# A six-block macaron network in float32 with eight expert routers: an order of steps of its own for each engine, padding moved out of the expert step, and smaller first transfers

**Trace summary.** The page is one execution under the profiler, slowest core; times in us unless marked ns, Lnnn a source line. Parts: engine busy times, 40 slices in busy tenths (PEclk is TensorE's granted clock), DMA queues, the critical chain, the costliest instruction groups (busy, mean ns, idle before and its releaser), DMA issues.

```text
span 333.5 us, 6912 instructions; the slowest of 8 cores (330.5 to 333.5 us)
## 1 busy us (share of the span) xinstructions
PE 318.5 (96%) x2561; PEld 251.4 (75%) x2561; DVE 209.8 (63%) x625; ACT 179.4 (54%) x384; POOL 99.3 (30%) x245
## 2 busy tenths in 40 slices
PE   5999998999899999999999999999999999999995
PEld 3899878998675445454898979998788686765795
DVE  3865685347788777336666765347868465574685
ACT  3545522265675465988827333262344758779621
POOL 4110238122201332445111109401356461650000
PEclk9999999999999999999999999999999699999999
DMA  6992000000000000000000000000000000000011
GB/s 137 339 299 102 1 0 3 2 0 1 2 0 2 0 3 0 2 0 2 2 1 2 2 0 2 1 3 0 2 1 0 2 0 3 2 0 3 2 32 34
DMA packets 2049, 8.25 MB, mean 25 GB/s; under 512 B 224, under 2 KB 992, under 8 KB 1760
## 3 DMA queue, kind: packets, MB, share of 16 engines
q1 hardware_dynamic: 2016, 7.81, 7.8%
HBM read 7.28 MB, written 0.52 MB: 23 GB/s over the span
## 4 chain that ended last, share of the span: by engine, by line
PE 81%; DVE 9%; ACT 4%; DMA 3%; issue 2%; SPq 0%; POOL 0%; DVEq 0%; ACTq 0%
PE psum L558 6%; PE psum L937 6%; PE psum L561 6%; PE psum L559 6%; PE psum L659 5%; PE psum L671 5%; PE psum L929 5%; PE psum L797 5%; PE psum L743 5%; PE psum L781 4%; PE psum L546 4%; PE psum L538 3%; PE psum L912 3%; DMA kT<-w_router_dram 3%; PE psum L698 3%; DVE hid L1652 2%
## 5 line engine op out<-in xcount | busy, mean ns | idle before, releaser
L1621 DVE TENSOR_REDUCE big_r<-psum 128x4 fp32r<-128x1024 f32 x32 | 38.0, 1222 | 15.5 <-PE psum L750 15.2
L1248 POOL TENSOR_TENSOR rstd<-var_eps,minus_half 128x2 f32<-128x2 f32 (+1 forms) x24 | 18.0, 754 | 89.1 <-DVE var_eps L1398 88.9
L937 PE MATMUL psum<-ones_r 128*128 128x512 f32 x113 | 40.8, 458 | 1.1 <-POOL warm_in L1210 1.1
L558 PE MATMUL psum<-big_r,rW_halves 128*128 128x256 f32 x128 | 37.1, 289 | 0.2 <-DVE rW_halves L1455 0.2
L559 PE MATMUL psum<-big_r,rW_halves 128*128 128x256 f32 x128 | 35.8, 279 | 0.0
L561 PE MATMUL psum<-big_r,rW_halves 128*128 128x256 f32 x128 | 35.7, 279 | 0.0
L1108 ACT ACTIVATE hid<-psum 128x1024 f32<-128x1024 f32 x24 | 24.6, 1027 | 3.2 <-PE psum L781 2.4
L937 PEld LDWEIGHTS psum<-ones_r 128*128 128x128 f32 x113 | 21.2, 209 | 5.3 <-issue 1.1
L558 PEld LDWEIGHTS psum<-big_r,rW_halves 128*128 128x128 f32 x128 | 24.1, 188 | 1.1 <-issue 0.8
L743 PE MATMUL psum<-kT_r,qT_r 128*128 128x512 f32 x64 | 22.8, 438 | 1.6 <-issue 1.0
L559 PEld LDWEIGHTS psum<-big_r,rW_halves 128*128 128x128 f32 x128 | 24.1, 188 | 0.0
(11 more groups left out here) (214 smaller groups left out, 801.2 us busy)
## 6 DMA issues: line engine op xcount, KB each, us to landing
w_expert<-w_expert_dram SPq DMA_DIRECT2D x2, 2048.0 KB, 18.2
kT<-w_router_dram SPq DMA_DIRECT2D x2, 512.0 KB, 8.9
qT<-w_quantised_dram SPq DMA_DIRECT2D x1, 576.0 KB, 21.7
w_dense<-w_dense_dram SPq DMA_DIRECT2D x1, 544.0 KB, 21.5
out_dram<-x SPq DMA_DIRECT2D x4, 128.0 KB, 2.5
x<-x_dram SPq DMA_DIRECT2D x1, 384.0 KB, 5.5
kT<-w_router_dram SPq DMA_DIRECT2D x1, 256.0 KB, 4.1
x<-x_dram SPq DMA_DIRECT2D x1, 128.0 KB, 2.4
```

Source lines behind the costliest of these rows:

```text
L558: pe.matmul(o, weights[0], high, start=start, stop=False)
L937: pe.matmul(out, ones_r[:, :], ones_r[:, None, :].to_broadcast([P, PSF // P, P]), start=True, stop=True, skip_group_check=True)
L1248: pool.tensor_tensor(rstd[s][:, 0:rows, :], var_eps[s][:, 0:rows, :], minus_half[:, 0:rows, :], ALU.pow) \
L1621: dve.tensor_reduce(qs[s][:, t, 4 * m:4 * m + 4, USED:USED + 1], cols("row_max", s, n, 0, 0, 2 * PSF).rearrange("p (g k) -> p g k", g=KV), ...
```

**Old kernel.**

| what | value |
|---|---|
| time, median of 3 runs | 334.58 us (334.53 to 335.76) |
| the profiled execution: its own time | 335.32 us |
| its span on the slowest core | 333.5 us (the cores: 330.5 to 333.5 us) |
| mean granted TensorE clock of that core | 0.988 |
| TensorE matmul busy | 318.5 us, 96% of the span, 2561 instructions |
| VectorE busy | 209.8 us, 63%, 625 instructions |
| ScalarE busy | 179.4 us, 54%, 384 instructions |
| GpSimd busy | 99.3 us, 30%, 245 instructions |
| chain that ended last, by engine | PE 81%, DVE 9%, ACT 4%, DMA 3%, issue 2% |
| the matmuls on ones (L937) | 113 of them, 40.8 us busy, mean 458 ns |

**Task.**

```python
def _L0_ffn_ref(x, ...):                       # routed experts
    h = relu(x @ rW1 + rb1); h = relu(h @ rW2 + rb2)           # 128 -> 512 -> 512
    scales = softmax(h @ rW3 + rb3)                            # 8 experts
    topk_scales, topk_experts = top_k(scales, 2)
    pos = exclusive cumulative count of earlier tokens with the same expert; keep = pos < 40
    dispatched[e, b, pos] = x
    hh = relu(dispatched @ eW1 + eb1)                          # 128 -> 512, per expert
    eout = hh @ eW2 + eb2                                      # 512 -> 128, per expert
    return sum over k of topk_scales * eout[e, b, pos] (0 where not kept)

def _L0_attn_ref(x, Wq, Wk, Wv, Wo):           # window of 128 to each side, 16 heads of 8, 4 kv heads
def _L1_attn_ref(x, ...):                      # q, k of unit length per head
    align = q . k
    modulation = (0.5 + 0.5 * tanh((align - 0.27) * 15)) * gate_q * gate_k
    return (modulation @ v) @ w_o + b_o
def _L1_ffn_ref(x, w_gate, w_up, w_down):      # integer weights / 127, hidden 384
    return (silu(x @ wg.T) * (x @ wu.T)) @ wd.T

x = x + 0.5 * _L0_ffn_ref(_layernorm(x), ...)
x = x + _L0_attn_ref(_layernorm(x), ...)
x = x + 0.5 * _L0_ffn_ref(_layernorm(x), ...)
x = x + 0.5 * _L1_ffn_ref(_layernorm(x), ...)
x = x + _L1_attn_ref(_layernorm(x), ...)
x = x + 0.5 * _L1_ffn_ref(_layernorm(x), ...)
```

**Modification.** The one merged list is replaced by four strings, one for each compute engine (ORDER), each with the streams' steps, the preparation of the weights, the expert pieces, the transposes of the shares and the padding as sequences of their own. The expert step becomes 11 pieces for each of the two rounds. Seven kinds of padding (and the adding of the output bias) become steps of GpSimd, placed by its string with waits of their own. The tile slotT moves from the memory of kT to that of qT, so that kT can be blanked as soon as the router weights have been split. The table EXTRA shrinks from 47 entries to four, and the matmuls on ones at the start go from 3 to 9; in all there are 19 of them instead of 113. The pack of small weights is split in two, the later part loaded behind the expert weights, and x comes in three transfers instead of two. In the diff below, lines that are only "..." mark what is left out: the same change of names in other places.

```diff
+FIRST_OF_REST, REST = 1, slice(2, 4)
 UNITS = NB * 8
 WIDE = 48
 SKEW = 2
+PIECES = E + SKEW + 1
...
-MERGE = (
-    ("0040303444310013002133213321121103100332020131220021223112322132"),
-    ("402002213021440201230132001300310310030110201011010011033130013313331223211221303213312330210223"
-     "1002103221113022320123021300233121123023120301021133321300233223232213122003122"),
-    ("103110103101011010030311203313310122113211130023110020320010222032003310321311230322133310002322"
-     "322303222312022320123232"),
-)
-
-AT_START = 3
-EXTRA = {("router1", 0, 0): 1, ("norm_t", 3, 0): 8, ("router2", 0, 0): 5, ("prefix", 2, 0): 2,
-         ("dispatch", 3, 0): 1, ("dispatch", 1, 0): 2, ("experts", 0, 0): 1, ("combine", 0, 0): 3,
-         ("norm_t", 2, 1): 2, ("qkv", 2, 0): 1, ("stack_t", 0, 0): 3, ("norm_t", 1, 1): 2,
-         ("row_max", 0, 1): 2, ("row_max", 0, 4): 2, ("stack_t", 1, 0): 4, ("window", 2, 1): 3,
-         ("norm_t", 0, 2): 1, ("router2", 0, 4): 1, ("prefix", 3, 1): 1, ("logits_sum", 2, 1): 1,
-         ("prefix", 2, 1): 1, ("experts", 0, 1): 3, ("slots", 0, 1): 1, ("combine", 3, 1): 1,
-         ("gate_up", 1, 0): 3, ("down", 0, 0): 4, ("qkv1", 1, 0): 2, ("slots", 2, 1): 2,
-         ("norm_t2", 0, 0): 6, ("norm_t", 3, 3): 3, ("gate_up", 3, 0): 4, ("down", 3, 0): 1,
-         ("split1", 1, 0): 1, ("stack1_t", 1, 0): 4, ("combine", 2, 1): 2, ("resonance", 1, 1): 2,
-         ("resonance", 1, 2): 1, ("split1", 0, 0): 2, ("norm_t", 2, 3): 4, ("resonance", 0, 1): 4,
-         ("resonance", 0, 3): 2, ("resonance", 2, 0): 1, ("project1", 1, 0): 1, ("resonance", 3, 7): 1,
-         ("norm_t", 3, 4): 6, ("gate_up", 1, 1): 1, ("down", 1, 1): 1}
+ORDER = {
+    "tensor": ("0010301030323332301101121032121232230212555555555556080217209031031000120023031002101101001103110202"
+               "1201133133311031331212322201302103301223322301223322310321030320132031213101231231302302322320212632"
+               "5555555555571081029211301030121323310210111111330111021000100020333003303303322332232102223222120231"
+               "032322"),
+    "scalar": ("5400441300100333233201131112222240033112255555555555608217009301122331200000300101111101113013203312"
+               "2332203223322310120033200113111332021333022222301632255555555557108291130012132311001111131003111120"
+               "000330020300033332233333222102222222103322"),
+    "gpsimd": ("0132b0c3aad120213ab0213ccbdd0000001111100011113332203223322133322232310022311c02aab1bbba301130203add"
+               "d32ccc2d1032"),
+    "vector": ("0040131004431230021133024333220011140033111222331222202135544555555555680070022229011113300013300203"
+               "0011111111222333333332222201000011110031100332330331122212331122113000033022233222632255155555555578"
+               "1100192012102110133023031231033121111111113020032000000000113323333333331200022222222221010333312022"
+               "310232322"),
+}
+
+AT_START = 9
+EXTRA = {("router2", 0, 0): 7, ("prefix", 3, 0): 1, ("dispatch", 2, 0): 1, ("resonance", 3, 4): 1}
...
+    "router1": ("rW1",), "small": ("rb1", "rb2", "rW3", "rb3"),
+    "later": ("eb1", "eb2", "gamma", "beta", "bo1"),
...
-PREPARE = (["split_router1", "split_router2", "split_router2", "small_router3"],
-           ["dequantise", "split_gate_up", "gains"], [])
+PREPARE = ["split_router1", "split_router2", "split_router2", "small_router3", "dequantise", "split_gate_up", "gains"]
+
+
+def pieces(i):
+
+    return ([2] if i < E else []) + (["a"] if i >= SKEW and (i - SKEW) % EG == 0 and i < E + SKEW else [])
+
+
+def hidden_use(k, e):
+
+    return "experts", 0, k * PIECES + e, 0
+
+
+def output_use(k, g):
+
+    i = g * EG + SKEW
+    return "experts", 0, k * PIECES + i, int(i < E)
...
-def schedule():
-
-    seen, out, stretches = {}, [], [[]]
-    for step in ROUND_STEPS:
-        if step == "experts":
-            stretches.append([])
-        else:
-            stretches[-1] += [step] * PARTS.get(step, 1)
-    for k, steps in enumerate(stretches):
-        if k:
-            out.append(("experts", 0, k - 1))
-            out += [("share_t", s, k - 1) for s in range(STREAMS)]
-        sequences = [steps] * STREAMS + [PREPARE[k]]
-        at = [0] * len(sequences)
-        for turn in MERGE[k]:
-            s = int(turn)
-            step = sequences[s][at[s]]
-            at[s] += 1
-            s = s % STREAMS
-            n = seen.get((step, s), 0)
-            seen[(step, s)] = n + 1
-            out.append((step, s, n))
-        assert at == [len(one) for one in sequences], at
+PADS = ["blank_keys", "pad_heads", "pad_values", "pad_keys1", "pad_values1", "pad_queries1", "add_bias"]
+def schedule(engine, names):
+
+    stream = [step for step in ROUND_STEPS if step in names and step not in ("experts", "share_t")
+              for _ in range(PARTS.get(step, 1))]
+    sequences = [stream] * STREAMS + [[step for step in PREPARE if step in names]] \
+        + [["experts"] * (2 * PIECES) if "experts" in names else []] \
+        + [["share_t"] * 2 if "share_t" in names else []] * STREAMS + [[step for step in PADS if step in names]] * STREAMS
+    at, seen, out = [0] * len(sequences), {}, []
+    for turn in ORDER[engine]:
+        one = int(turn, 16)
+        step = sequences[one][at[one]]
+        at[one] += 1
+        s = one if one < STREAMS else 0 if one < STREAMS + 2 else (one - STREAMS - 2) % STREAMS
+        n = seen.get((step, s), 0)
+        seen[(step, s)] = n + 1
+        out.append((step, s, n))
+    assert at == [len(one) for one in sequences], (engine, at)
...
-    STEPS = schedule()
-    PLAN = bank_plan(STEPS)
-    VALUES_FIRST = values_first(STEPS)
+    ON_ARRAY = schedule("tensor", ON_TENSOR | {"window", "resonance"})
+    PLAN = bank_plan(ON_ARRAY)
+    VALUES_FIRST = values_first(ON_ARRAY)
...
-        slotT = k_flat[:, 0:E * NSB * CAP].rearrange("p (e b c) -> p e b c", e=E, b=NSB)
+        slotT = q_flat[:, 3 * FH:3 * FH + E * NSB * CAP].rearrange("p (e b c) -> p e b c", e=E, b=NSB)
...
-                sp.dma_start(x_all[:, 1:STREAMS], x_in[:, 1:STREAMS]).then_inc(x_in_done[1], 16)
+                sp.dma_start(x[FIRST_OF_REST], x_in[:, FIRST_OF_REST]).then_inc(x_in_done[1], 16)
+                sp.dma_start(x_all[:, REST], x_in[:, REST]).then_inc(x_in_done[2], 16)
                 half = HC * RH // 2
                 sp.dma_start(pack_tiles["router2"][:, 0:half], w["router2"][:, 0:half]).then_inc(pack_in["router2"], 16)
                 sp.dma_start(pack_tiles["router2"][:, half:2 * half], w["router2"][:, half:2 * half]) \
                     .then_inc(router2_rest, 16)
-                for pack in ("expert1", "expert2", "dense", "quantised"):
+                for pack in ("expert1", "expert2", "later", "dense", "quantised"):
                     load(pack)
                 for s in range(STREAMS):
                     wait_read(sp, "down", s, 1, 0)
-                    sp.dma_start(out[:, s], x[s]).then_inc(x_out_done[s], 16)
-                for s in range(STREAMS):
-                    sp.wait_ge(x_out_done[s], 16)
+                    sp.dma_start(out[:, s], x[s]).then_inc(x_out_done, 16)
+                sp.wait_ge(x_out_done, 16 * STREAMS)
...
                 def experts(s, n):
 
+                    k, i = n // PIECES, n % PIECES
                     if n == 0:
                         pe.wait_ge(pack_in["expert1"], 16)
                         pe.wait_ge(pack_in["expert2"], 16)
-                    for one in range(STREAMS):
-                        for b in range(NB):
-                            wait_read(pe, "dispatch", one, n, b)
-                    for i in range(E + SKEW):
-                        if i < E:
-                            wait_free(pe, "experts", s, n, E // EG + i)
-                            for c in range(HC):
-                                last = pe.matmul(expert_hidden(s, n, i, c),
-                                                 W["eW1"][:, i, c * P:(c + 1) * P],
-                                                 slotT[:, i, :, :].rearrange("p b c -> p (b c)"),
-                                                 start=True, stop=True)
-                            last.then_inc(full("experts", s, n, E // EG + i), 1)
-                        e = i - SKEW
-                        if e < 0:
-                            continue
+                    if i == 0:
+                        for one in range(STREAMS):
+                            for b in range(NB):
+                                wait_read(pe, "dispatch", one, k, b)
+                    if i < E:
+                        wait_free(pe, *hidden_use(k, i))
+                        for c in range(HC):
+                            last = pe.matmul(expert_hidden(k, i, c), W["eW1"][:, i, c * P:(c + 1) * P],
+                                             slotT[:, i, :, :].rearrange("p b c -> p (b c)"),
+                                             start=True, stop=True)
+                        last.then_inc(full(*hidden_use(k, i)), 1)
```

(160 more changed lines are left out.)

27 lines of the change are left out of this document (10 added, 17 removed).

**Outcome.** Change in run time: +5.4%.

The change made the kernel slower: 353.37 us (352.93 to 355.42, 6 runs) against 335.17 us for the kernel before, a ratio of 1.0538 with a 95% interval of 1.0509 to 1.0566. That is 18.2 us more, and outside the forecast range of 314 to 337 us. In some executions of any of these kernels two or more cores show a mean granted clock of 0.84 to 0.93, and the kernel's time is some per cent longer: such executions are left out of the ratios, and in the last two comparisons, where every execution was of this kind, only single cores can be compared.

The account below looks back on a forecast made before the run. The prediction took TensorE to bound the kernel. From 334.6 us it took off 12 us for removed matmuls on ones and added 2.5 us for the clock, giving about 325 us, with a range of 314 to 337 us.

Parts of the forecast that it names:

- the sentence on the start: First 15 us: the kernel waits for the router weights, where one more transfer and a smaller pack cancel, so no change.
- TensorE as the bound: Whole kernel: TensorE bounds it, busy for 96% of the span and 81% of the chain of waits.
- The matmuls on ones as the gain: Nearly all behind the first 30 us: removing 94 frees at most 23 us, about half covering waits; 12 us gained.
- The clock: Where TensorE is less busy: fewer matmuls on ones mean more places at 1.2 GHz, charged 2 to 3 us in all.
- The way to the other side: Whole kernel: waits replace all removed matmuls, clock at 0.50 some 16 us more, about 342 us; slower by over 0.5%: 0.15.

Follow-up runs that it names:

- the last two comparisons: Changed kernel, wait at first use, plus 10 matmuls on ones at the start: 346.59 us; also 16 at 242 to 265 us: 340.89 us; kernel before: 353.64 us.

**Why the prediction was wrong.**

**The main cause of the slowdown is one wait, which the new order of ScalarE moved to the kernel's first step.** ScalarE waits there for the late pack of small weights (the biases of the experts among them), which the change loads behind 4 MB of expert weights and which lands at 26.4 us. The engine that waits holds back everything behind it in its stream: the rounding of the first router weight started at 26.40 instead of 5.40 us, and TensorE's first router matmul at 27.91 instead of 6.90 us. With the wait moved to the expert piece that first reads the pack, and nothing else changed, the kernel took 336.75 us instead of 353.37 us. With such a wait alone added to the kernel before, it took 1.0574 times as long (1.0525 to 1.0624), as long as with the whole change (1.0538). So 16.6 of the 18.2 us are this wait. The delay was not made up later: cores with a clock of 0.992 or more took 343.1 to 343.5 us with the early wait and 324.3 to 325.4 us with it moved. The Trainium skill (PSUM — Partial Sum Buffer, Engine vs sequencer instructions) says that ScalarE's queue is strictly first in, first out; the trace agrees: ScalarE stood 24.1 us before an instruction that started at 4.22 us on one core once the wait was moved.

**The step that failed** is the sentence on the start: the first 15 us wait for the router weights, and one more transfer and a smaller pack cancel. It counted the sizes and the number of transfers, and not who waits for them. The split moved a pack from the third transfer to behind the expert weights, and ScalarE waits for that pack where it reaches the first expert piece. In the kernel before, the expert step lay behind the whole router stretch; in the new string for ScalarE the digit of the expert pieces is the first one. The string and the wait were both part of the change and could be read before; of the two, the diff as it is printed with the change shows the string alone. Priced at zero, the step cost 16.6 us. With the wait moved, the first expert matmul still started at 54.2 to 57.0 us, against 52.7 us on a core of the kernel before; how much of that is the transfers and how much the clock was not separated.

**TensorE as the bound:** true for the kernel before (96% busy), and of no help for this change. It held until another engine kept TensorE from starting. Its share of the chain fell from 81% to 63%, and it idled for 21.2 us at one point.

**The matmuls on ones as the gain:** the prediction took 23 us (94 matmuls of 0.245 us) as the ceiling and 12 us of it as gained, less 2 to 3 us for the clock. Both terms were mis-sized. With 96 of them taken out of the kernel before and its order kept, the time was 0.9956 of what it was (0.9925 to 0.9986), 1.5 us less instead of 9.5 us. Single cores at the same mean clock, 0.987 or 0.988, separate the two terms: 333.1 to 334.3 us before, 325.0 to 327.2 us without the 96, and 325.5 us for the one such core of the changed kernel with the wait moved. So the missing matmuls were worth some 6 to 9 us at one clock (an estimate from nine cores), under the ceiling and under the 12 us. Putting 96 back at the old steps of the changed kernel with the wait moved cost 4.7 us (341.46 against 336.75 us), though the clocks rose from between 0.949 and 0.993 to between 0.980 and 1.000.

**The clock:** the direction was right and the size too small. With the wait moved, all cores of the profiled execution ran at 0.959 to 0.976, and the slowest took 335.0 us, where cores of the same kernel at 0.993 took 324.3 to 325.4 us. That is some 10 us, against 3 us between the slowest and the fastest core of the kernel before (333.5 and 330.5 us). The difference, some 7 us (an estimate), is what the clock took back, against the 2 to 3 us forecast. The time follows the slowest core, and which core gets the long stretch at 1.2 GHz differs from one execution to the next. With 26 matmuls on ones added at places where TensorE was idle, 21 of the 22 cores above 0.96 had a clock of 0.993 or more, and these took 323.2 to 326.9 us; with only the 10 of them at the start, none of 8 such cores had. The Trainium skill (TensorE: Matmul & The Clock Gate, HAM oscillation — how this bites in real kernels) tells of TensorE idling between bursts and then working at half clock; here the clock fell to 0.50 by the end of a window in which TensorE was busy for 2.18 of 4 us, and stayed at 1.00 where it was busy for 3.73 of 4 us.

**The way to the other side** was named as waits in place of all the removed matmuls and some 16 us more at the low clock, with 342 us. The second half came: with the early wait moved, the slowest core had a clock of 0.50 to 0.57 from 260 to 280 us. The first did not, as the 6 to 9 us above show, and the two together left the kernel at about the time of the kernel before (336.75 against 335.09 us). The loss came from a wait that the prediction didn't look for.

**What the new orders are worth** is not shown. On cores whose clock held, the changed order with the wait moved and few matmuls on ones takes 323.2 to 326.9 us against 330.3 to 334.3 us for the kernel before, about 2% less. But the old order without 96 of these matmuls comes as low, 325.0 to 327.2 us at a clock of 0.987, so the missing matmuls account for this gain and nothing is seen of the four strings, the padding, the place of slotT or the split of x; none of them was tried alone. What the whole kernel takes with the clock held on all eight cores was not measured.

**What to carry to other kernels.**

When a change reorders an engine's stream, list the waits that stand in each moved step, above all those under "first time" conditions, and ask when what they wait for lands; an empty step with a wait in it is not empty. When a load is moved back in the queue, look for every engine's first wait on it, and put that wait at the instruction that reads the data. Where matmuls stand that only keep TensorE busy, count their cost and their use anew in a new order, place them where TensorE is idle in it, and judge by the slowest core's granted clock as well as by the time. Before a gain is credited to a new order, compare it with the old order under the same removal and at the same clock.

**What the runs showed of the hardware that was not expected.**

- A long stretch at the low clock came here without a long idle time before it. In the changed kernel with the early wait moved, the largest wait of TensorE in front of the fall was 1.93 us, behind a table load of ScalarE of 1.28 us (it ended at 261.2 us on core 6), and the granted clock of that core was 0.57 and then 0.50 from 260 to 280 us, while TensorE was busy for 18.1 of those 20 us. The Trainium skill (ScalarE activation tables: per-element evaluation and per-set limits, What a function is on this engine) gives 1283 ns for such a load; the trace agrees with 1.28 us.
- Cores that run the same program differ in it: in one execution the stretch at the low clock began between 255 and 260 us on cores 1 and 4, and after 260 us on core 6, and lasted 10 us on core 4 and 20 us on core 6. The spans of that execution differ by 7.7 us (327.3 us on cores 4 and 5 to 335.0 us on core 6); in the kernel before they differ by 3.0 us.
